# Two-layer gated cross-attention kernel: GpSimd's constants moved behind the first power, ScalarE's table loaded early, weight splits at slots -4 to -1

## The chip, the cores and the metric

One core of one Trainium2 chip runs the whole program in one launch. The metric is the device time of that core in microseconds (us), as a median of runs; beside it stands one profiled execution of the same program. Engines are called by their short names in the rows: PE is TensorE (PEld its weight loads), DVE is VectorE, ACT is ScalarE, POOL is GpSimd, SP is SyncE, which issues most DMAs.

## What is computed

The input is x, 16 batches of 112 rows of 256, and a context of 375 rows of 256 for each batch. Four blocks are added to x one after the other, each on the layer-normed x and scaled by the tanh of a gate:

- cross-attention with 16 heads of 64: a second layer norm with gamma and beta, `q = xn @ w_q`, `k, v = split(context @ w_kv)`, softmax over 375 keys, an output projection;
- a Fourier mixing with a sparse complex weight;
- cross-attention with one head of 256;
- a mixture of 16 experts, of which each row uses 4.

The change touches the beginning of the first block only: the norm of batch 0, its context, and the preparation of `w_kv`, a 256 x 2048 matrix whose left half makes keys and whose right half makes values.

## The kernel before

Products that need more than one pass of the fast matrix format are split: a matrix `a` is kept as a rounded high part and a low part `a - high`, and a product is made of three passes (high x high, high x low, low x high). This is done for the context (`ctxT_hi`, `ctxT_lo`), for the keys (`kx`, `k_low`), the values and for `w_kv` (`wkv_hi`, `wkv_lo`). `w_kv` lies raw in `stage_w` in four quarters: 0 and 1 for the keys of the first and the last four pairs of heads, 2 and 3 for the two halves of the values. ScalarE's `split(n)` (line 973) copies quarter n into the high part as soon as its DMA has landed (`ld_wkv[n]`), and then VectorE (quarters 0 and 2, line 1534) or GpSimd (quarters 1 and 3, line 955) takes the difference.

The work is ordered by hand in slots. Every engine's program is a loop over slots `g` from -10 on, and in each slot the engine does what is due there, in the order in which its loop lists it. A batch takes 16 slots. Batch 0 has its variance at slot -10 (VectorE) and the power -0.5 of it in the same slot (GpSimd, line 920), the normed rows at -8, their transposes (`x`) and the first context transposes (`c` 0) at -5, the second context transposes (`c` 1) at -4, queries (`q` 0) and the first keys (`k` 0) at -3, `k` 1 and the values `v` 0 at -1, the first scores and `v` 1 at slot 0, `k` 2 at slot 1, `v` 2 and the second scores at slot 2, `q` 1, `k` 3 and the first transposes of probabilities at slot 3. Projections share two banks of PSUM in turn: a projection waits until the one before last has been evicted by ScalarE and, where there is a low part, by VectorE (the waits under `if use >= 2`). Within a slot ScalarE does its splits first, then evictions of heads, then projections in their order; VectorE does its differences of `w_kv` first as well, then maxima, then the low parts; GpSimd does its differences late in its slot.

`AT_SPLIT` holds the slots of the four splits, by quarter:

```python
        AT_SPLIT = (-3, 1, -1, 3)
...
                if g in AT_SPLIT:
                    split(AT_SPLIT.index(g))
```

TensorE waits for the low part of quarter 0 ahead of `k` 0, of quarter 1 ahead of `k` 4 (slot 5), of quarter 2 ahead of `v` 0 and of quarter 3 ahead of `v` 3 (slot 6); SP waits for all four ahead of its slot 4, where it overwrites `stage_w`.

GpSimd's program begins, ahead of its loop, with two small DMAs (gamma and beta, line 769), three one-column fills, the identity matrix (`ident`: a fill and a select), and then constants for the mixture of experts: fills, iotas, casts, 120 one-column fills of `done_by` (line 797), two more selects, and last the eight one-column fills of the last column of `ctxT` (line 805). Three increments of `s_zero` mark the way: two guard GpSimd's own order, and the third tells VectorE (slot 0) and TensorE (`k` 0) that everything is written. TensorE waits for `s_ident` before its first slot. At slot -8 GpSimd scales gamma (line 933), after a wait for both small DMAs, and ScalarE waits for that at slot -5, before it evicts the transposes of the normed rows (line 984). At slot 2 GpSimd multiplies the gates into several rows (lines 936 to 944) after VectorE's product of two gates, and at slot 3 it scales the second pair of probabilities (line 928).

ScalarE's program begins with two DMAs for `w_q`, on its own queue. Its table of functions is loaded automatically ahead of its first function, which is line 984. SP's program begins with the DMAs of x and the context of batch 0, then the four quarters of `w_kv` in the order 0, 2, 1, 3, then fourteen small or broadcast ones.

Of the kernel before, what the change touches and what calls it, by code (L numbers as in the profile page):

```python
# [18 lines left out]
F32 = mybir.dt.float32  # L19
# [267 lines left out]
def program(nc, sb, event, sem, banks, ident, k_low, qx_lo, zeros, earlier, ones, seen, sel, tile_f, wkv, stage_w, tile_bufs,  # L287
# [5 lines left out]
    with scope:  # L293
# [120 lines left out]
        ld_dft = sem("ld_dft")  # L414
        s_ident = sem("s_ident")
        s_zero = sem("s_zero")
        s_low = sem("s_low")
        s_gates = sem("s_gates")
        s_rows = sem("s_rows")
# [133 lines left out]

        SETUP = (9, 10, 11, 12, 14, 15, 17)
        AT_GATES = 2
        AT_SPLIT = (-3, 1, -1, 3)
        AT_GW = 3 * KT


# [207 lines left out]
        def _(eng):  # L767
# [2 lines left out]
                              allow_slow_non_contiguous=True).then_inc(ld_ln, 16)  # L770
            for n, value in enumerate((-0.5, EPS, 1.5)):
                eng.memset(consts[:, n:n + 1], value)
            eng.memset(ident[:, :], 0.0).then_inc(s_ident, 1)
            eng.memset(earlier[:, :, :], 1.0).then_inc(s_zero, 1)
            eng.wait_ge(s_ident, 1)
            eng.affine_select(out=ident[:, :], in_=ident[:, :], compare_op=ALU.not_equal, fill=1.0,
                              base=0, pattern=[[-1, 128]], channel_multiplier=1).then_inc(s_ident, 1)
            eng.memset(ones[:, :], 1.0)
            eng.memset(b1_r[:, :].bitcast(F32), 0.0)
            eng.memset(sel[:, :].bitcast(F32), 0.0)  # L780
            eng.memset(before[:, :], 1.0)
            eng.memset(seen[:, :], 0.0)
            for c in range(TOPK):
                eng.memset(choice[:, c:c + 1], float(c))
            eng.iota(region_i[:, :], pattern=[[REGION, NE]], base=0, channel_multiplier=0)
            eng.iota(small_i[:, 0:NE], pattern=[[TILE, NE]], base=TILE, channel_multiplier=0)
            eng.iota(small_i[:, NE:2 * NE], pattern=[[REGION // TILE, NE]], base=0, channel_multiplier=0)
            eng.iota(small_i[:, 2 * NE:2 * NE + 1], pattern=[[0, 1]], base=0, channel_multiplier=1
                     ).then_inc(s_zero, 1)
            eng.wait_ge(s_zero, 2)  # L790
            eng.tensor_copy(region[:, :], region_i[:, :])
            eng.tensor_copy(steps[:, :], small_i[0:TQ, 0:NE])
            eng.tensor_copy(e_tiles[:, :], small_i[0:TQ, NE:2 * NE])
            eng.tensor_copy(tile_f[:, :], small_i[:, 2 * NE:2 * NE + 1])
            for n in range(YB):
                for j in range(12):
                    eng.memset(done_by[:, n, j:j + 1], float(n + YB * j))
            eng.affine_select(out=before[:, :], in_=before[:, :], compare_op=ALU.is_gt, fill=0.0,
                              base=0, pattern=[[1, TQ]], channel_multiplier=-1)
            eng.affine_select(out=earlier[:, :, :], in_=earlier[:, :, :], compare_op=ALU.is_gt, fill=0.0,  # L800
                              base=0, pattern=[[1, NE], [-1, NE]], channel_multiplier=0)
            for par in range(2):
                for k in range(KT):
                    for c in ctxT:
                        last = eng.memset(c[par][:, k, SK:SKE].bitcast(F32), 0.0)
            last.then_inc(s_zero, 1)

            def tail(g):

# [103 lines left out]
            for g in range(FIRST, LAST):  # L913
                if g == AT_BIAS:
                    eng.wait_ge(ld_b1, 32)
                    eng.dma_start(b1_r[0:2 * NE, :], b1_row[:, :]).then_inc(f_bias, 16)
                nx = due(g, AT_LN)
                if nx:
                    e_mv_h.wait_ge(eng, nx, 1)
                    e_rs_h.done(eng.tensor_tensor(ln_h[:, 9:10], ln_h[:, 8:9], consts[0:TQ, 0:1], ALU.pow))  # L920
                for k in SLOT_TILES.get(g - LAST_BODY, ()):
                    tile(k)
                tail(g)
                for p in range(NP):
                    st = due(g, AT_S[p] + 1)
                    if st:
                        e_rinv.wait_ge(eng, st, p + 1)
                        e_prob.done(eng.tensor_tensor(  # L928
                            prob[0:TQ, p % 2, :, :], prob[0:TQ, p % 2, :, :],
                            rinv[:, 2 * p:2 * p + 2].unsqueeze(2).broadcast_to([TQ, 2, SK]), ALU.mult))  # L930
                if g == AT_XN:
                    eng.wait_ge(ld_ln, 32)
                    eng.tensor_scalar(cols[:, GAMMA, :], cols[:, GAMMA, :], -0.5, None, ALU.mult
                                      ).then_inc(s_gamma, 1)
                if g == AT_GATES:
                    eng.wait_ge(s_gates, 2)
                    for n, c in enumerate((5, 2, 1)):
                        eng.tensor_scalar(rows[:, n, :], rows[:, n, :], gt[:, c:c + 1], None, ALU.mult)
                    eng.tensor_scalar(cols[:, RMS, :], cols[:, RMS, :], -0.5, None, ALU.mult)
                    eng.tensor_scalar(row_rms[:, :], row_rms[:, :], -0.5, None, ALU.mult)  # L940
                    eng.tensor_scalar(gt[:, 6:7], gt[:, 3:4], -0.5, None, ALU.mult)
                    eng.tensor_scalar(cols[:, BQ, :], cols[:, BQ, :], scale_1, None, ALU.mult
                                      ).then_inc(s_rows, 1)
                    eng.wait_ge(s_rows, 1)
                nx = due(g, AT_XB0)
                if nx:
                    e_x.wait_ge(eng, nx, 1)
                    e_tl_dve.wait_ge(eng, nx, 1, -1)
                    e_xb0.done(eng.tensor_tensor(xb0[:, :], x_in[:, nx.par, :], rows[0:TQ, 0, :],
                                                 ALU.add))  # L950
                tail_end(g)
                for n, turn in ((1, 3), (3, 4)):
                    if g == AT_SPLIT[n]:
                        eng.wait_ge(s_wkv, turn)
                        eng.tensor_tensor(w_kv_part(wkv_lo, n), w_kv_part(w_kv_in, n),
                                          w_kv_part(wkv_hi, n).bitcast(F32), ALU.subtract
                                          ).then_inc(s_wkv_lo[n], 1)
                lists(g)
# [4 lines left out]
        def _(eng):  # L963

            for n in range(2):
                eng.dma_start(wq[:, :, n * 512:(n + 1) * 512],
                              w_q.rearrange("(k p) n -> p k n", p=128)[:, :, n * 512:(n + 1) * 512]
                              ).then_inc(ld_wq[n], 16)

            def split(n):  # L970

# [624 lines left out]
        def _(eng):  # L1596
# [61 lines left out]
            def projection(step, kind, n):  # L1658
# [15 lines left out]
                if kind == "k" and n == 0:  # L1674
                    eng.wait_ge(kv_dve, KV_LO[use_of(step, "c", 1) + 1])
                    if step is ZERO:
                        eng.wait_ge(s_zero, 3)
                        eng.wait_ge(s_low, 1)
                if kind == "k" and n % 4 == 0 and step is ZERO:
                    eng.wait_ge(s_wkv_lo[n // 4], 1)  # L1680
# [317 lines left out]
```

## Time and profile before

| | us |
|---|---|
| median of 3 runs | 1131.77 |
| lowest, highest run | 1130.25, 1132.34 |
| the profiled execution, its own time | 1130.72 |
| its span, first to last instruction | 1129.0 |
| busy: TensorE | 1061.0 (94%) |
| busy: VectorE | 793.7 (70%) |
| busy: ScalarE | 714.1 (63%) |
| busy: GpSimd | 521.2 (46%) |

Busy time is an average over the whole span. The change concerns its first 45 us, so the views that matter are those of that stretch: the timeline of each engine, the DMAs issued there, and the windows with the granted clock.

### The profile page before, as it was taken

To read this page: it belongs to the slowest core of one execution; us is meant where nothing else is said; L and a number is where in the kernel's file an instruction comes from. 1 tells how busy PE (TensorE), PEld (TensorE's weight loads), DVE (VectorE), ACT (ScalarE), POOL (GpSimd) and SP (SyncE) were. 2 spreads that over 40 slices of the span, in tenths; PEclk is the share of its full clock that TensorE was granted. 3 is DMA by queue.
4 is the path that set the end of the run, shared out by engine and by line. 5 is a ranking of instruction groups with operands and counts; after the bars stand their busy time and mean duration, and the time that the engine had idled before them with its cause. 6 is when DMAs were issued, how large, how long until landed. Compare 5 with 4: busy or idle time off the path is not lost. (4 is left out here: it accounts for less than half of the span.)

```text
span 1129.0 us, 22472 instructions
## 1 busy us (share of the span) xinstructions
PE 1061.0 (94%) x7105; PEld 968.6 (86%) x7105; DVE 793.7 (70%) x1998; ACT 714.1 (63%) x1836; POOL 521.2 (46%) x745
## 2 busy tenths in 40 slices
PE   4899999999999999999999999999998778989996
PEld 3789989999989999898999999989997668979984
DVE  3555786868687777777776868787776765766665
ACT  2655767676767667676767676766765535646650
POOL 3522345454445546354545454554643314564451
PEclk9999999999999999999999999999998969999997
DMA  6232122222323232321222222222123512355369
GB/s 176 69 109 78 47 50 69 58 67 55 82 59 80 52 85 56 77 65 50 65 61 65 51 71 52 63 55 67 45 49 87 186 43 87 108 160 161 135 208 286
DMA packets 77570, 98.47 MB, mean 87 GB/s; under 512 B 14460, under 2 KB 69374, under 8 KB 77201
## 3 DMA queue, kind: packets, MB, share of 16 engines
q1 hardware_dynamic: 68064, 79.04, 26.4%
q0 software_dynamic: 8848, 16.96, 4.3%
q8 instruction: 61, 1.00, 0.4%
q10 hardware_dynamic: 544, 1.05, 0.3%
q14 instruction: 53, 0.43, 0.1%
HBM read 44.08 MB, written 23.03 MB: 59 GB/s over the span
## 5 line engine op out<-in xcount | busy, mean ns | idle before, releaser
L928 POOL TENSOR_TENSOR prob<-prob,rinv 112x750 f32<-112x750 f32 x128 | 184.2, 1439 | 301.3 <-DVE rinv L1556 301.1
L1014 ACT ACTIVATE prob<-ps_s,negmax 112x375 f32<-112x375 f32 x256 | 144.7, 570 | 200.1 <-DVE negmax L1551 196.0
L1654 PE MATMUL ps_kv<-ctxT_hi,wkv 128*128 128x376 f32 x512 | 138.2, 351 | 2.0 <-DVE v_lo L1232 1.3
L1563 DVE TENSOR_TENSOR pT_lo<-ps_pt,pT_hi 125x672 fp32r<-125x672 f32 x128 | 108.5, 847 | 27.9 <-ACT pT_hi L1121 27.8
L1551 DVE TENSOR_REDUCE negmax<-ps_s 112x2 f32<-112x750 f32 x128 | 118.8, 928 | 1.7 <-PE ps_s L1900 1.6
L1654 PE MATMUL ps_kv<-wkv,ctxT_hi 128*125 128x512 f32 x384 | 111.7, 413 | 4.5 <-DVE k_low L1228 2.9
L1232 DVE TENSOR_TENSOR v_lo<-ps_kv,v_hi 125x512 fp32r<-125x512 f32 x96 | 66.0, 688 | 65.7 <-ACT v_hi L1004 62.5
L1909 PE MATMUL ps_pt<-ident,prob 112*125 112x112 f32 x768 | 104.0, 272 | 2.9 <-POOL prob L928 2.9
L887 POOL DMA_INDIRECT places<-ysb,place_i x72 | 71.2, 989 | 73.8 <-ACT ysb L1087 61.6
L1228 DVE TENSOR_TENSOR k_low<-ps_kv,kx 128x376 fp32r<-128x376 f32 x128 | 70.0, 547 | 47.7 <-issue 36.4
L1121 ACT ACTIVATE pT_hi<-ps_pt 125x672 fp32r<-125x672 f32 x128 | 93.6, 732 | 6.7 <-PE ps_pt L1909 1.0
L1909 PEld LDWEIGHTS ps_pt<-ident,prob 112*125 112x125 f32 x768 | 94.2, 189 | 3.4 <-POOL prob L928 3.4
L1900 PE MATMUL ps_s<-kx,qx_hi 128*112 128x376 f32 x256 | 94.7, 370 | 0.4 <-ACT prob L1014 0.4
L1654 PEld LDWEIGHTS ps_kv<-ctxT_hi,wkv 128*128 128x128 f32 x512 | 87.4, 190 | 5.5 <-issue 1.2
L1900 PE MATMUL ps_s<-kx,qx_lo 128*112 128x376 f32 x256 | 86.1, 336 | 0.0
L1654 PEld LDWEIGHTS ps_kv<-wkv,ctxT_hi 128*125 128x125 f32 x384 | 67.0, 188 | 17.0 <-ACT v_hi L1004 5.4
L1514 DVE TENSOR_TENSOR tT_lo<-ps_s,tT_hi 128x512 fp32r<-128x512 f32 (+1 forms) x76 | 50.3, 662 | 42.8 <-ACT tT_hi L1075 41.7
L1942 PE MATMUL ps_ot<-pT_hi,v_hi 125*128 125x224 f32 x384 | 73.9, 301 | 0.8 <-issue 0.5
L863 POOL DMA_INDIRECT entries<-entry,at x64 | 61.8, 965 | 23.4 <-issue 15.1
L1001 ACT ACTIVATE kx<-ps_kv 128x376 fp32r<-128x376 f32 x128 | 62.0, 484 | 15.1 <-PE ps_kv L1654 11.0
L1109 ACT ACTIVATE oT<-ps_ot 64x112 f32<-64x112 f32 x256 | 65.3, 255 | 8.0 <-PE ps_ot L1942 6.5
L867 POOL DMA_INDIRECT rows_by_expert<-row,at x64 | 59.8, 934 | 19.5 <-issue 19.5
(304 smaller groups left out, 2728.3 us busy)
## 6 DMA issues: line engine op xcount, KB each, us to landing
kx<-k_low SPq DMA_DIRECT2D x256, 94.0 KB, 2.1
xg<-rows_by_expert SPq DMA_DIRECT2D x72, 128.0 KB, 2.1
qx_hi<-qx_hi SPq DMA_DIRECT2D x64, 112.0 KB, 2.2
zb<-places SPq DMA_DIRECT2D x16, 448.0 KB, 14.1
ctx_in<-in_ctx SPq DMA_DIRECT2D x16, 375.0 KB
stage_w<-in_L_ffn_mlp_w SPq DMA_DIRECT2D x16, 256.0 KB, 4.3
arena<-in_L_ffn_mlp_w SPq DMA_DIRECT2D x16, 256.0 KB, 6.0
stage_w<-in_L_xattn_w_kv SPq DMA_DIRECT2D x4, 512.0 KB, 12.1
```

What stands on the lines that cost most here:

```text
L887: eng.indirect_dma_start(places[:, :], bass.IndirectOffsetOnAxis(place_i[:, n:n + 1], 0), ysb[:, j % YB, :], None).then_inc(f_z[j % YB], 16)
L928: e_prob.done(eng.tensor_tensor(prob[0:TQ, p % 2, :, :], prob[0:TQ, p % 2, :, :], rinv[:, 2 * p:2 * p + 2].unsqueeze(2).broadcast_to([TQ, ...
L1014: e_exp.done(eng.activation(prob[0:TQ, p % 2, half, :], S[0:TQ, half, 0:SK], ACT.Exp, bias=negmax[:, h:h + 1], accum_out=rowsum[:, h:h + 1]))
L1121: e_pt_hi.done(eng.activation(pT_hi[:, :, :, :].rearrange("p h k t -> p h (k t)"), PT[0:KEYT, :, 0:NKEY * TQ], ACT.Copy))
L1228: ins = eng.tensor_tensor(k_low[:, n % 2, :], bank[:, 0:SKE], kx[:, n, 0, :].bitcast(F32), ALU.subtract)
L1232: ins = eng.tensor_tensor(v_lo[0:KEYT, n % NKEY, at], bank[0:KEYT, :], v_hi[0:KEYT, n % NKEY, at].bitcast(F32), ALU.subtract)
L1551: e_max.done(eng.tensor_reduce(negmax[:, 2 * p:2 * p + 2], S[0:TQ, :, 0:SK], AX.X, ALU.max, negate=True))
L1563: e_pt_lo.done(eng.tensor_tensor(pT_lo[:, :, :, :].rearrange("p h k t -> p h (k t)"), PT[0:KEYT, :, 0:NKEY * TQ], pT_hi[:, :, :, :].bitcas ...
L1654: last = eng.matmul(out_, lhs(i, k), rhs(j, k), start=(n == 1), stop=(n == KT * len(PASSES)))
L1900: last = eng.matmul(S[0:TQ, half, 0:SKE], qx[n][:, half, p, :], kx[:, p, half, :], start=(n == 0), stop=(n == 1))
L1909: last = eng.transpose(PT[0:KEYT, half, k * TQ:(k + 1) * TQ], prob[0:TQ, p % 2, half, k * KEYT:(k + 1) * KEYT], ident[0:TQ, 0:TQ])
L1942: last = eng.matmul(OT[:, 0:2 * TQ].rearrange("p (h t) -> p h t", t=TQ), vv[i][0:KEYT, k, p * 128:(p + 1) * 128], pT[j][:, :, k, :], start ...
```

## The change

Three things, by the diff:

- GpSimd: the fills of the last column of `ctxT` and the identity come first, with a semaphore of their own for the former (`s_ends`). All other constants go into a function `constants()`, called once at slot -8, behind the scaling of gamma, which itself stands behind the power of batch 0. The third increment of `s_zero` moves to the last constant.
- ScalarE: ahead of its loop it waits for the identity and runs one activation, 112 x 1, into a column of `rowsum` that is overwritten later; so the table is loaded there.
- The four splits stand at slots -4 (quarter 0), -3 (quarter 2), -2 (quarter 1) and -1 (quarter 3), on ScalarE and on the engine that takes the difference alike.

```diff
+        s_ends = sem("s_ends")
...
-        AT_SPLIT = (-3, 1, -1, 3)
+        AT_SPLIT = (-4, -2, -3, -1)
...
             for n, value in enumerate((-0.5, EPS, 1.5)):
                 eng.memset(consts[:, n:n + 1], value)
-            eng.memset(ident[:, :], 0.0).then_inc(s_ident, 1)
-            eng.memset(earlier[:, :, :], 1.0).then_inc(s_zero, 1)
-            eng.wait_ge(s_ident, 1)
-            eng.affine_select(out=ident[:, :], in_=ident[:, :], compare_op=ALU.not_equal, fill=1.0,
-                              base=0, pattern=[[-1, 128]], channel_multiplier=1).then_inc(s_ident, 1)
-            eng.memset(ones[:, :], 1.0)
...
             for par in range(2):
                 for k in range(KT):
                     for c in ctxT:
                         last = eng.memset(c[par][:, k, SK:SKE].bitcast(F32), 0.0)
-            last.then_inc(s_zero, 1)
+            last.then_inc(s_ends, 1)
+            eng.memset(ident[:, :], 0.0).then_inc(s_ident, 1)
+            eng.wait_ge(s_ident, 1)
+            eng.affine_select(out=ident[:, :], in_=ident[:, :], compare_op=ALU.not_equal, fill=1.0,
+                              base=0, pattern=[[-1, 128]], channel_multiplier=1).then_inc(s_ident, 1)
+            def constants():
+
+                eng.memset(earlier[:, :, :], 1.0).then_inc(s_zero, 1)
+                eng.memset(ones[:, :], 1.0)
...
+                for n in range(YB):
+                    for j in range(12):
+                        eng.memset(done_by[:, n, j:j + 1], float(n + YB * j))
...
+                eng.affine_select(out=earlier[:, :, :], in_=earlier[:, :, :], compare_op=ALU.is_gt, fill=0.0,
+                                  base=0, pattern=[[1, NE], [-1, NE]], channel_multiplier=0).then_inc(s_zero, 1)
...
                     eng.tensor_scalar(cols[:, GAMMA, :], cols[:, GAMMA, :], -0.5, None, ALU.mult
                                       ).then_inc(s_gamma, 1)
+                    constants()
...
+            eng.wait_ge(s_ident, 2)
+            eng.activation(rowsum[:, 0:1], ident[0:TQ, 0:1], ACT.Identity)
...
                     if step is ZERO:
-                        eng.wait_ge(s_zero, 3)
+                        eng.wait_ge(s_ends, 1)
                         eng.wait_ge(s_low, 1)
```

## Rows read from the trace of the kernel before

**Rows 1.** The page's slices: TensorE's busy tenths in 40 equal parts of the span.

```profile
PE   4899999999999999999999999999998778989996
```

**Rows 2.** Timeline, 0 to 20 us: start, length, engine, line, operation [idle before <-releaser].

```profile
2.30 0.77 POOL L769 DMA_DIRECT2D cols<-in_L_xattn_ln_beta  x1
...
4.54 0.15 DVE L1259 TENSOR_SCALAR ln_h<-ln_h 112x1 f32<-112x1 f32 x1
...
5.75 4.01 POOL L797 MEMSET done_by<- 112x1 f32 x120
...
10.70 0.57 POOL L920 TENSOR_TENSOR ln_h<-ln_h,consts 112x1 f32<-112x1 f32 x1
...
12.72 0.83 PE L1730 MATMUL ps_kv<-ident,ctx_in 125*128 125x125 f32 x3
13.03 1.28 ACT L984 ACT_TABLE_LOAD   x1 [13.03 <-PE ps_kv L1690]
...
15.59 0.55 DVE L1214 TENSOR_TENSOR ctxT_lo<-ps_kv,ctxT_hi 128x375 fp32r<-128x375 f32 x1 [3.42 <-ACT ctxT_hi L993]
...
16.29 3.73 PE L1737 MATMUL ps_kv<-xnT,wq 128*128 128x112 f32 x16 [0.24 <-DVE ctxT_lo L1214]
...
19.69 0.97 PE L1654 MATMUL ps_kv<-ctxT_hi,wkv 128*128 128x376 f32 x2
```

**Rows 3.** DMA, 0 to 10.8 us: packets by size; ScalarE's queue (packets, MB, share).

```profile
DMA packets 1596, 2.49 MB, mean 230 GB/s; under 512 B 140, under 2 KB 627, under 8 KB 1596
...
q10 hardware_dynamic: 544, 1.05, 29.4%
```

**Rows 4.** DMA issues of the first 60 us: queue, count, KB each, us to landing.

```profile
cols<-in_L_xattn_ln_beta POOLq DMA_DIRECT2D x1, 1.0 KB, 6.9
...
stage_w<-in_L_xattn_w_kv SPq DMA_DIRECT2D x1, 512.0 KB, 11.4
...
kx<-k_low SPq DMA_DIRECT2D x14, 94.0 KB, 2.1
```

**Rows 5.** Tile `stage_w`, 0 to 45 us: ns min/median/max, first and last start.

```profile
L605 SPq DMA_DIRECT2D stage_w<-in_L_xattn_w_kv x4: 464/701/1861, 1.7 to 4.7; - x4
L973 ACT ACTIVATE wkv<-stage_w x4: 1048/1055/1062, 16.5 to 37.1; 128x1024 fp32r<-128x1024 f32 x4
L1534 DVE TENSOR_TENSOR wkv<-stage_w,wkv x2: 1226/1226/1226, 17.5 to 23.9; 128x1024 fp32r<-128x1024 f32 x2
L955 POOL TENSOR_TENSOR wkv<-stage_w,wkv x2: 2357/2368/2378, 34.5 to 44.6; 128x1024 fp32r<-128x1024 f32 x2
...
DMA to landing us min/median/max: 11.4/12.1/12.8
```

**Rows 6.** Timeline, 20 to 33 us.

```profile
20.05 1.09 ACT L997 ACTIVATE qx_hi<-ps_kv 64x448 fp32r<-64x448 f32 x2 [2.53 <-PE ps_kv L1737]
...
21.24 1.26 DVE L1220 SCALAR_TENSOR_TENSOR qx_lo<-ps_kv,qx_hi 64x448 fp32r<-64x448 f32 x2 [2.47 <-ACT qx_hi L997]
21.89 0.48 ACT L1001 ACTIVATE kx<-ps_kv 128x376 fp32r<-128x376 f32 x1 [0.75 <-PE ps_kv L1654]
...
22.64 0.58 PE L1654 MATMUL ps_kv<-ctxT_hi,wkv 128*128 128x376 f32 x2 [0.79 <-DVE qx_lo L1220]
...
25.13 2.07 PE L1654 MATMUL ps_kv<-wkv,ctxT_hi 128*125 128x512 f32 x4 [1.23 <-DVE wkv L1534]
...
28.09 0.60 ACT L1004 ACTIVATE v_hi<-ps_kv 125x512 fp32r<-125x512 f32 x1 [3.18 <-PE ps_kv L1654]
...
30.44 0.57 ACT L1014 ACTIVATE prob<-ps_s,negmax 112x375 f32<-112x375 f32 x1 [1.75 <-DVE negmax L1551]
...
32.03 1.06 ACT L973 ACTIVATE wkv<-stage_w 128x1024 fp32r<-128x1024 f32 x1
```

**Rows 7.** Timeline of TensorE at the second transposes of probabilities.

```profile
43.97 0.91 PE L1909 MATMUL ps_pt<-ident,prob 112*125 112x112 f32 x6 [2.88 <-POOL prob L928]
```

**Rows 8.** Windows: PE, PEld, DVE, ACT, POOL busy; granted clock, DMA share, GB/s.

```profile
26.00:27.00 1.00, 1.00 (x3) 0.71 (x3) 0.00 (x0) 0.00 (x0) 0.00 (x0) 0.50 0.30 65
```

More of the change, by code:

```diff
@@ L772, in _ @@
                 eng.memset(consts[:, n:n + 1], value)
-            eng.memset(ident[:, :], 0.0).then_inc(s_ident, 1)
-            eng.memset(earlier[:, :, :], 1.0).then_inc(s_zero, 1)
-            eng.wait_ge(s_ident, 1)
-            eng.affine_select(out=ident[:, :], in_=ident[:, :], compare_op=ALU.not_equal, fill=1.0,
-                              base=0, pattern=[[-1, 128]], channel_multiplier=1).then_inc(s_ident, 1)
-            eng.memset(ones[:, :], 1.0)
[L779 to L801, printed above, removed]
             for par in range(2):
@@ L805, in _ @@
                         last = eng.memset(c[par][:, k, SK:SKE].bitcast(F32), 0.0)
-            last.then_inc(s_zero, 1)
+            last.then_inc(s_ends, 1)
[6 more added lines that the diff above has]
+                eng.memset(ones[:, :], 1.0)
+                eng.memset(b1_r[:, :].bitcast(F32), 0.0)
+                eng.memset(sel[:, :].bitcast(F32), 0.0)
+                eng.memset(before[:, :], 1.0)
+                eng.memset(seen[:, :], 0.0)
+                for c in range(TOPK):
+                    eng.memset(choice[:, c:c + 1], float(c))
+                eng.iota(region_i[:, :], pattern=[[REGION, NE]], base=0, channel_multiplier=0)
+                eng.iota(small_i[:, 0:NE], pattern=[[TILE, NE]], base=TILE, channel_multiplier=0)
+                eng.iota(small_i[:, NE:2 * NE], pattern=[[REGION // TILE, NE]], base=0, channel_multiplier=0)
+                eng.iota(small_i[:, 2 * NE:2 * NE + 1], pattern=[[0, 1]], base=0, channel_multiplier=1
+                         ).then_inc(s_zero, 1)
+                eng.wait_ge(s_zero, 2)
+                eng.tensor_copy(region[:, :], region_i[:, :])
+                eng.tensor_copy(steps[:, :], small_i[0:TQ, 0:NE])
+                eng.tensor_copy(e_tiles[:, :], small_i[0:TQ, NE:2 * NE])
+                eng.tensor_copy(tile_f[:, :], small_i[:, 2 * NE:2 * NE + 1])
+                for n in range(YB):
+                    for j in range(12):
+                        eng.memset(done_by[:, n, j:j + 1], float(n + YB * j))
+                eng.affine_select(out=before[:, :], in_=before[:, :], compare_op=ALU.is_gt, fill=0.0,
+                                  base=0, pattern=[[1, TQ]], channel_multiplier=-1)
+                eng.affine_select(out=earlier[:, :, :], in_=earlier[:, :, :], compare_op=ALU.is_gt, fill=0.0,
+                                  base=0, pattern=[[1, NE], [-1, NE]], channel_multiplier=0).then_inc(s_zero, 1)
             def tail(g):
```

## The prediction

> **What bounds the kernel now.** I read the page's slices of engine occupancy first: there TensorE is at nine tenths in nearly every slice but the first, where it has four [rows 1]. So the body is bound by TensorE, and whatever brings the body forward should be kept to the end; the only cheap idle time is the head. Then I read the head's timeline, engine by engine. VectorE has the variance of batch 0 at 4.69 us, but GpSimd, which must raise it to the power -0.5, is still writing constants, 120 one-column fills of `done_by` among them (4.01 us), and reaches the power at 10.70. From there a chain runs: normed rows, their transposes, ScalarE's table load of 1.28 us behind them at 13.03, the query projection at 16.29, the first keys (k0) at 19.69 [rows 2].
>
> The DMA view says what would be late next. The context of batch 0 is 375 rows of 1 KB, behind 112 such rows of x. By 10.8 us, 627 packets are under 2 KB and 140 of them under 512 B: the other 487 are exactly 112 + 375, so the context is in at about 10.8, not earlier, and I take 11.0 for its semaphore. The second queue has moved both halves of w_q by then (544 packets) [rows 3]. The first quarter of the key and value weights lands 11.4 us after its issue at 1.7, at 13.1; the last was issued at 4.7 and lands by 17.5 at the latest. ln_beta, issued at 2.30, lands at 9.2 [rows 2, 4, 5]. None of this moves with the change.
>
> **Part 1, constants behind the power.** In front of the power stay two small DMA issues, three fills, the eight one-column fills of the context's ends and the identity with its select. The eight fills add 0.27 at the pace of `done_by` (4.01 for 120), so I estimate the end of this list near 4.3, and the power runs as soon as the variance is there, at 4.75. From power to the end of the row transposes took 2.33 us (10.70 to 13.03), so they end near 7.1, six microseconds earlier [rows 2]. Most of that is not kept. GpSimd now meets the wait for gamma and beta before the constants, and ScalarE needs gamma: 9.2 instead of long past. The context's transposes wait for 11.0. The constants themselves took less than the 7.6 us between the second DMA issue and the power (3.07 to 10.70); put behind the scaling of gamma at 9.6 they end by 17.2 at the latest; their first reader on VectorE is at slot 0, near 24, so I cost them at nothing; were they not over by then, each microsecond would go onto the first softmax.
>
> **Part 2, the table.** ScalarE waits for the identity (4.3), loads its table and runs one 112x1 activation, over by 6 us in a stretch in which it had nothing to do. It takes 1.28 us off the chain [rows 2]. But with the context at 11.0 that step is no longer what ends last: its gain is inside the following sum and I count none separately.
>
> **Part 3, splits earlier.** ScalarE's four copies take 1.05 us each, VectorE's two differences 1.23, GpSimd's two 2.36 to 2.38 [rows 5]. I rebuild the order with these durations.
>
> - Context: first transposes 11.0 to 11.9 (0.83 for three), evicted 12.45, low part 0.55, done 13.05. The query projection waits for this bank: 13.1, and the first keys can follow 3.40 later (16.29 to 19.69), at 16.5 [rows 2].
> - ScalarE's split of quarter 0 now stands ahead of the second context eviction and waits for 13.1: done 14.2, eviction 14.7, VectorE's difference to 15.5, the low part of the context 16.05. So k0 starts at 16.5 rather than 19.69: **-3.2** [rows 2, 5]. Price of the new wait: none as long as quarter 0 lands by 13.5.
> - Queries: evicted 16.9 to 18.0, low part 18.1 to 19.35 (1.09 and 1.26). k0's two evictions at 18.75 to 19.75. The second keys (k1) wait for the query's low part: 19.4 against 22.64, still -3.2. Both remaining ScalarE splits now stand between k0's and k1's evictions: 19.75 to 21.85, then k1's own to 22.85 [rows 5, 6].
> - Values: before, v0 waited 1.23 us for VectorE's difference of quarter 2, which came behind k0. Now that difference is done at 17.3, and v0 follows k1's six matmuls (some 1.3 us at the pace of 22.64) at 20.75, against 25.13. The evicted v0 was at 28.09 and the first exponent at 30.44, 2.35 later [rows 6]. Now the eviction waits for the later of ScalarE (22.85) and v0. With TensorE at full clock v0 takes half of its old 2.96 us (25.13 to 28.09) and is over by 22.3, the eviction at 22.9 and the exponent at 25.25: **-5.2** in all. The shift of k0 by DMA, 2.1 us to landing, has arrived by 23.1 [rows 4] and is not last.
> - ScalarE's third split, 1.06 us at 32.03, stood between v1's and k2's evictions, on the way to the second row maximum [rows 6]. It is gone from there. That is worth 1.06 if nothing else ends as late, nothing if VectorE's work covers it all; the first is nearer, since ScalarE ran without a pause there: **-0.8**. The fourth split at slot 3 lies behind the second exponent, and what came next on that path was GpSimd's gate products: 0.
> - GpSimd's differences move to 20.9 to 25.6, before the first probabilities, which follow the exponents of 25.25, so nothing waits for them; SP's wait for them goes too, and held only loads needed later: 0.
>
> **Sum.** -5.2 - 0.8 = -6.0 us when the second transposes of probabilities start, 43.97 before, 38.0 after; their 2.88 us wait for GpSimd stays [rows 7]. From there TensorE is the bound [rows 1], and I let the whole shift through. The profiled execution took 1130.72 us (span 1129.0): 1124.7. It lies 1.05 under the median of the three runs, so against the median 1131.77 - 6.0 = **1125.8**.
>
> **The clock, row against rule.** Before, TensorE's granted clock stood at 0.50, the 1.2 GHz level, from 26 to 27 us, after the engine had been idle 0.79 us before k1 and 1.23 before v0 [rows 6, 8]. The sum takes the gap before v0 as gone and so the full clock. The Trainium skill, "TensorE: Matmul & The Clock Gate", section "Part 1: The HAM clock gate", says that an engine that has idled falls back to half its clock, and that the moment of the change differs from run to run; the fall at 25 agrees. By that rule the new head, in which TensorE stops from 7.1 to 11.0 and again before k1, may run slow just where full speed is counted: rival 1.
>
> **Rivals.**
> 1. *Half clock through k1 and v0.* k0's pairs took 0.97 us and k1's 0.58 [rows 2, 6], so k1's six matmuls cost 1.2 more and v0 starts at 21.9; at its old 2.96 us it ends at 24.9, and the exponent comes at 27.25, 2.0 later: 1127.8. Against it: one gap less. The skill's rule above is this rival. Chance 0.15.
> 2. *Context later than counted.* The trace's other bound is its first use, 12.72 [rows 2]. Everything from k0 on would come 1.6 us later: 1127.4. For it: no row gives the semaphore. Against: the packet count. Chance 0.06.
> 3. *Faster still.* TensorE already at full clock in q0 and k0: k0 starts 0.45 earlier and lasts 1.2 less; some 1.5 us: 1124.3. Chance 0.07.
> 4. *The shift is swallowed.* GpSimd's gate products ahead of the second probabilities turn out to hang on a load rather than on VectorE's gate product, and the 2.88 us wait [rows 7] grows by what was won: 1130 to 1132. Chance 0.05. No row shows such a load late.
> 5. *Slower.* ScalarE now meets the wait for quarter 0 before the second context eviction, and everything queues behind it. Beyond 13.5 each microsecond of that landing goes straight into k0. The change turns into a loss once quarter 0 lands after 19.5; at 22.5, twice its present delay, the kernel takes 1134.8. Against: the four landings lie within 11.4 to 12.8 us of issue [rows 5], and no queue is touched. Chance 0.03. That the early activation fails to bring the table is possible too, but then the load falls into ScalarE's idle time before 9.2 anyhow.
>
> **How the numbers follow.** My forecast, 5 to 7 us faster, has 0.64. Rivals 1 to 3 are faster too, together 0.28; rival 4 is no change (0.2% is 2.3 us, about what this kernel's measurement can tell), 0.05; rival 5 slower, 0.03. The range runs from 1123.6 (rival 3 and half a microsecond of the runs' own spread of 2.1) to 1128.8 (rival 1 with 1.0 of that spread); it leaves out rivals 4 and 5 and the tails.
>
> **What would show it.** In the new profile: the power near 4.75; a table load near 4.3; the context's first transposes waiting for a DMA until about 11; ScalarE's first split at 13.1; k0 at 16.5, v0 near 20.8, the first exponent near 25.3; the second probability transposes near 38 with about 2.9 us idle before them. I am wrong if the context's transposes start well before or after 11, if k1 or v0 run at 1.2 GHz, or if the distance won by 38 us is not there at the end.

## The result and the profile after

The changed kernel took 1127.18 us as the median of 20 runs (1123.89 to 1132.05), the kernel before 1131.0 in the same set (1127.0 to 1134.2): a ratio of 0.9971, 95% interval 0.9959 to 0.9984. The profiled execution took 1126.56 us, span 1124.8 (before: 1130.72 and 1129.0). It is faster, as forecast and inside the range, but by 3.8 us and not by 6; a second timing of the same two kernels gave 3.3.

The page's slices of TensorE still show a low first slice and nines behind it [rows 1]:

```profile
PE   4899999999999999999999999999998778989995
```

The timeline of the first 20 us (start, length, engine, line, operation, idle before and what ended it) answers to [rows 2]:

```profile
1.81 1.28 ACT L976 ACT_TABLE_LOAD   x1 [1.81 <-issue]
...
4.86 0.57 POOL L923 TENSOR_TENSOR ln_h<-ln_h,consts 112x1 f32<-112x1 f32 x1 [0.73 <-DVE ln_h L1267]
...
9.41 0.24 POOL L936 TENSOR_SCALAR cols<-cols 128x2 f32<-128x2 f32 x1 [3.98 <-DMA cols<-in_L_xattn_ln_beta]
...
11.44 1.51 PE L1738 MATMUL ps_kv<-ident,ctx_in 125*128 125x125 f32 x6 [4.36 <-DMA ctx_in<-in_ctx]
...
12.36 0.48 ACT L1001 ACTIVATE ctxT_hi<-ps_kv 128x375 fp32r<-128x375 f32 x1 [1.83 <-PE ps_kv L1738]
12.74 1.05 ACT L981 ACTIVATE wkv<-stage_w 128x1024 fp32r<-128x1024 f32 x1
...
13.65 3.61 PE L1745 MATMUL ps_kv<-xnT,wq 128*128 128x112 f32 x16 [0.70 <-DVE ctxT_lo L1222]
...
15.65 1.12 POOL L806 TENSOR_SCALAR_AFFINE_SELECT before<-before 112x112 f32<-112x112 f32 x1
...
17.03 0.59 PE L1662 MATMUL ps_kv<-ctxT_hi,wkv 128*128 128x376 f32 x2
```

The power no longer waits for constants, and DMA is what ends the idle times: beta ends GpSimd's, the context ends TensorE's. The first split (12.74) waits for nothing; the rival that made the change a loss needed a landing after 19.5.

The timeline from 20 to 33 us answers to [rows 6], and TensorE's row at the second transposes of probabilities to [rows 7]:

```profile
20.42 4.74 POOL L959 TENSOR_TENSOR wkv<-stage_w,wkv 128x1024 fp32r<-128x1024 f32 x2 [3.18 <-ACT wkv L981]
...
20.99 1.09 PE L1662 MATMUL ps_kv<-wkv,ctxT_hi 128*125 128x512 f32 x4
...
22.58 0.60 ACT L1012 ACTIVATE v_hi<-ps_kv 125x512 fp32r<-125x512 f32 x1 [0.29 <-PE ps_kv L1662]
...
23.89 1.30 DVE L1548 TENSOR_TENSOR sel<-ident 32x16 fp32r<-32x16 f32 x1
...
25.11 0.92 DVE L1559 TENSOR_REDUCE negmax<-ps_s 112x2 f32<-112x750 f32 x1
...
26.07 0.57 ACT L1022 ACTIVATE prob<-ps_s,negmax 112x375 f32<-112x375 f32 x1 [2.89 <-DVE negmax L1559]
```

```profile
38.65 0.91 PE L1917 MATMUL ps_pt<-ident,prob 112*125 112x112 f32 x6 [2.91 <-POOL prob L931]
```

Values are evicted when forecast (22.58 for 22.9), although k0 started 0.5 us late: its first pair of products took 0.59 us here and 0.97 in [rows 2], so its eviction was not late. What was not forecast stands right behind: VectorE's addition of a 32x16 selector takes 1.30 us. It starts inside GpSimd's differences and ends at 25.19, and these end at 20.42 + 4.74 = 25.16. The row maximum comes behind it, so the exponent is at 26.07 for the 25.25 forecast, and the transposes are at 38.65 for 38.0.

The forecast let that distance through to the end. In these two traces the distance first grows and then shrinks. The windows of the changed kernel (busy time of PE, PEld, DVE, ACT, POOL; then granted clock, DMA share, GB/s), and the row maxima on both sides of the place, of the kernel before (L1551) and the changed one (L1559):

```profile
64.00:65.00 1.00, 1.00 (x9) 0.97 (x9) 0.87 (x5) 0.00 (x0) 0.00 (x0) 0.90 0.00 0
...
66.00:67.00 1.00, 1.00 (x7) 1.00 (x6) 0.00 (x0) 0.26 (x1) 1.00 (x1) 0.50 0.00 0
...
68.00:69.00 1.00, 1.00 (x10) 1.00 (x9) 0.62 (x1) 0.00 (x0) 0.00 (x0) 0.90 0.00 0
```

```profile
67.62 0.93 DVE L1551 TENSOR_REDUCE negmax<-ps_s 112x2 f32<-112x750 f32 x1
...
76.93 0.93 DVE L1551 TENSOR_REDUCE negmax<-ps_s 112x2 f32<-112x750 f32 x1
```

```profile
61.44 0.93 DVE L1559 TENSOR_REDUCE negmax<-ps_s 112x2 f32<-112x750 f32 x1
...
72.38 0.93 DVE L1559 TENSOR_REDUCE negmax<-ps_s 112x2 f32<-112x750 f32 x1
```

From 64.8 to 68.2 us TensorE is granted 0.50, the 1.2 GHz level, though busy all through; shortly before, from 61.58 to 63.91, it ran products of one column. The kernel before ran the same products, at 67.75 to 70.09, and no fall followed. The changed kernel is 6.18 us ahead at the first of these row maxima and 4.55 at the second. The kernel before was at half clock elsewhere, at 25.1 to 28.5 [rows 8] and 45.5 to 49.0 us, and at full clock here. So the 6.18 is read at a point where the kernel before had had two such stretches and the changed one none: it is more than the edit had won.

### The profile page after: what moved, and what is told of

It is laid out like the page before. It is cut to its first block and busy times, and to the rows that moved or that the text cites. A ratio compares the mean times of both kernels' runs of the same rounds, so it can differ in the third digit from the quotient of the medians.

```text
span 1124.8 us, 22473 instructions
## 1 busy us (share of the span) xinstructions
PE 1057.7 (94%) x7105; PEld 967.9 (86%) x7105; DVE 794.4 (71%) x1998; ACT 713.3 (63%) x1837; POOL 521.2 (46%) x745
## 5 line engine op out<-in xcount | busy, mean ns | idle before, releaser
L1559 DVE TENSOR_REDUCE negmax<-ps_s 112x2 f32<-112x750 f32 x128 | 118.8, 928 | 1.7 <-PE ps_s L1908 1.6
L1095 ACT ACTIVATE ysb<-ps_ot,weight 128x256 f32<-128x256 f32 x72 | 34.1, 473 | 55.6 <-issue 46.0
```

Source lines behind the costliest of these rows:

```text
L1559: e_max.done(eng.tensor_reduce(negmax[:, 2 * p:2 * p + 2], S[0:TQ, :, 0:SK], AX.X, ALU.max, negate=True))
```

## The experiments

**One part alone, and one part taken away.** The edits, against the changed kernel for the first and third, against the kernel before for the second:

```diff
 constants only
-        AT_SPLIT = (-4, -2, -3, -1)
+        AT_SPLIT = (-3, 1, -1, 3)
-            eng.wait_ge(s_ident, 2)
-            eng.activation(rowsum[:, 0:1], ident[0:TQ, 0:1], ACT.Identity)
 splits only
-        AT_SPLIT = (-3, 1, -1, 3)
+        AT_SPLIT = (-4, -2, -3, -1)
 no early table
-            eng.wait_ge(s_ident, 2)
-            eng.activation(rowsum[:, 0:1], ident[0:TQ, 0:1], ACT.Identity)
```

> The changed kernel with the four splits back at slots -3, 1, -1, 3 and without the early activation; only the constants stand behind the power. Theory (the move of the constants carries the gain, the context's landing near 11.4 us caps it, the early splits add little): k0 starts near 17.0 as with the whole change, v0 near 21.7 because quarter 2's difference comes behind k0 again, VectorE's small addition for the expert selector is short again (about 0.15 us, GpSimd idle beside it), the first exponent comes at 25.8, and the third split costs the second maximum some 0.8, so that the second transposes of probabilities start near 39.2, 4.8 us before the kernel before's 43.97. Ratio to the kernel before 0.9955 to 0.9975. Rival (the early splits carry the gain): the second transposes start after 41.5, and the ratio is above 0.9985.

> The kernel before with only the splits at slots -4, -3, -2, -1; constants ahead of the power, table loaded late. Theory: the power stays at 10.7, k0 stays near 19.7, v0 comes at 23.9 instead of 25.1 because quarter 2's difference no longer follows k0, but VectorE's small addition at slot 0 now stands beside GpSimd's two differences and is held up until one of them ends (more than 1 us instead of 0.15), so the first maximum comes 0.5 to 1 us earlier and the second transposes of probabilities 1 to 2 us earlier than 43.97. Ratio 0.998 to 1.0. Rival (the splits carry the gain): second transposes at or before 41, ratio below 0.9975.

> The changed kernel without the early activation: constants behind the power and early splits as they are. Theory (the table's 1.28 us lie in ScalarE's wait for gamma and for the context, landing near 9.4 and 11.4): the load starts near 9.5 and ends near 10.8, the transposed normed rows are evicted by 11.7, the first context eviction still comes at 12.4, k0 at 17.0, the second transposes of probabilities at 38.7 within 0.3; the time is that of the whole change within 0.15%. Rival (the early table is a part of the gain of its own): k0 and the second transposes 1.0 to 1.3 us later, the ratio to the kernel before 0.001 higher than that of the whole change.

Measured: constants only 1128.53 us, ratio 0.9978 (0.9964 to 0.9992); splits only 1130.82, 0.9995 (0.998 to 1.0009); no early table 1127.39, 0.9975 (0.9957 to 0.9993). The constants carry what can be measured. With the table loaded late the time is the same, as expected. The splits alone bring 2.37 us at the second transposes against the first trace of the kernel before (1 to 2 were expected) and nothing in the time. The three transposes came at 40.47, 41.60 and 40.01; 39.2 and 38.7 had been expected of the first and the third. In the timeline without the early table:

```profile
10.03 1.28 ACT L990 ACT_TABLE_LOAD   x1 [10.03 <-POOL cols L936]
...
12.02 1.51 PE L1736 MATMUL ps_kv<-ident,ctx_in 125*128 125x125 f32 x6 [4.99 <-DMA ctx_in<-in_ctx]
...
16.01 1.74 DVE L1540 TENSOR_TENSOR wkv<-stage_w,wkv 128x1024 fp32r<-128x1024 f32 x1
...
17.64 0.97 PE L1660 MATMUL ps_kv<-ctxT_hi,wkv 128*128 128x376 f32 x2
...
18.41 0.83 PE L1660 MATMUL ps_kv<-ctxT_lo,wkv 128*128 128x376 f32 x2
...
19.75 0.48 ACT L1007 ACTIVATE kx<-ps_kv 128x376 fp32r<-128x376 f32 x1 [0.67 <-PE ps_kv L1660]
...
21.76 4.74 POOL L959 TENSOR_TENSOR wkv<-stage_w,wkv 128x1024 fp32r<-128x1024 f32 x2 [5.06 <-ACT wkv L979]
...
24.96 1.57 DVE L1546 TENSOR_TENSOR sel<-ident 32x16 fp32r<-32x16 f32 x1
```

The transposes are 1.36 us later than in the changed kernel, and the rows show where it comes from. The context landed 0.58 us later. Then k0's three pairs of products took 0.97, 0.83 and 0.68 us for 0.59, 0.51 and 0.51, some 0.7 more, so that their eviction is 1.34 late (19.75 for 18.41). ScalarE's last two copies follow that eviction, GpSimd's differences wait for the copies, the addition ends with the differences, and the row maximum comes behind it, each as late. VectorE's difference of 1.74 us instead of 1.22, beside GpSimd's select, is not on this chain: v0, which needs it, runs behind k1 without a wait. The table's load is over before the context is there. With the constants only, the slower pace held through k1, and the row maximum came at 25.98; so its distance to the changed kernel is not the value of the splits and the table alone. Where GpSimd's differences stand elsewhere (constants only), the addition is short again:

```profile
25.89 0.15 DVE L1546 TENSOR_TENSOR sel<-ident 32x16 fp32r<-32x16 f32 x1
```

**The selector's addition.** First it was moved into GpSimd's constants, then it was left on VectorE but written with one operand:

```diff
 selector on GpSimd
-                    eng.tensor_tensor(sel[...], ident[0:2 * NE, 0:NE], ident[0:2 * NE, NE:2 * NE], ALU.add)
...
                 eng.wait_ge(s_zero, 2)
+                eng.wait_ge(s_ident, 2)
+                eng.tensor_tensor(sel[...], ident[0:2 * NE, 0:NE], ident[0:2 * NE, NE:2 * NE], ALU.add)
 one operand
-                    eng.tensor_tensor(sel[...], ident[0:2 * NE, 0:NE], ident[0:2 * NE, NE:2 * NE], ALU.add)
+                    eng.tensor_reduce(sel[...], ident[0:2 * NE, 0:2 * NE].rearrange("p (a n) -> p n a", a=2),
+                                      AX.X, ALU.add)
```

> The changed kernel with the one small addition for the expert selector (32 x 16, both inputs in SBUF) moved from VectorE's slot 0 into GpSimd's constants. With the change it took 1.30 us instead of 0.15 on VectorE, from 23.89 to 25.19, beside GpSimd's two differences of 20.42 to 25.16, right ahead of the first row maximum. Theory (VectorE's operation with two inputs in SBUF is held while GpSimd's difference runs): the first maximum starts at 24.0 instead of 25.11, the first exponent at 25.0 instead of 26.07, the second transposes of probabilities near 37.6 instead of 38.65, and the time falls by about 1 us, some 0.001 of it. Rival (VectorE was held by something else, for example by a wait for the constants or for the scores, and its first maximum will be held as well): the first maximum stays at 25.1 and nothing changes.

On GpSimd VectorE is no longer held, and the head comes forward by half of what was expected: row maximum at 24.54 for 24.0, transposes at 38.10 for 37.6. k0 was at the slower pace again, its eviction at 19.04 for 18.41. The time did not come forward: 1131.18 us, ratio 0.9997 (0.9982 to 1.0012). More than was won is lost again in the batches, which take 52.95 us each instead of 52.59. The slip sits at one place of each batch. The low part of the queries, first in the changed kernel, then with the selector on GpSimd:

```profile
235.18 1.26 DVE L1228 SCALAR_TENSOR_TENSOR qx_lo<-ps_kv,qx_hi 64x448 fp32r<-64x448 f32 x2 [0.19 <-ACT qx_hi L1005]
```

```profile
234.56 1.25 DVE L1231 SCALAR_TENSOR_TENSOR qx_lo<-ps_kv,qx_hi 64x448 fp32r<-64x448 f32 x2 [0.53 <-ACT qx_hi L1008]
```

VectorE comes 0.34 us late to a result that is ready, and everything behind it is late by as much. Either its stream, shorter by one instruction, does it, or GpSimd's, longer by one, or the head being that early. The next run separates the head from the streams.

> The changed kernel with the selector's addition at slot 0 written as a sum over one viewed operand: VectorE then reads one SBUF operand instead of two, at the same place, behind the same waits, and its stream keeps its length. Theory (the 1.30 us of that addition are a wait for the SBUF port while GpSimd's difference runs, and an instruction with one SBUF operand doesn't take part): the addition takes 0.2 to 0.4 us, the first row maximum starts near 24.2 to 24.5 instead of 25.11, the second transposes of probabilities near 37.8 instead of 38.65, the time is 0.8 us under the changed kernel's. Rival (whatever VectorE does on SBUF beside that difference waits for it): it still takes 1.3 and nothing moves. For the 0.35 us that each later batch lost when the addition was moved to GpSimd: if that came from VectorE's stream being shorter by an instruction, batches take 52.59 here; if it came from the first batch being that early, 52.95.

With one operand (1126.53 us, 0.9966, 0.9949 to 0.9984):

```profile
18.14 0.83 PE L1664 MATMUL ps_kv<-ctxT_lo,wkv 128*128 128x376 f32 x2
...
21.64 4.74 POOL L959 TENSOR_TENSOR wkv<-stage_w,wkv 128x1024 fp32r<-128x1024 f32 x2 [4.08 <-ACT wkv L981]
...
22.34 1.74 PE L1664 MATMUL ps_kv<-wkv,ctxT_hi 128*125 128x512 f32 x4
...
25.90 0.17 DVE L1549 TENSOR_REDUCE sel<-ident 32x16 fp32r<-32x32 f32 x1
25.99 0.92 DVE L1561 TENSOR_REDUCE negmax<-ps_s 112x2 f32<-112x750 f32 x1
```

The selector takes 0.17 us in the middle of GpSimd's differences (21.64 to 26.38), as the port theory wants it. Batches take 52.6 again, two of them 0.2 to 0.4 more. The expected 24.2 for the row maximum was missed, for another reason: in this execution pairs of key products took 0.83 us instead of 0.51 and the four products of v0 1.74 instead of 1.09, which is rival 1 of the prediction. A second trace of the same kernel:

> The changed kernel with the one-operand selector once more, for an execution in which the first keys and values don't run at half clock: in the last one pairs of key products took 0.83 us and v0 2.3 us, and the first row maximum came at 25.99. Theory: without that, the selector 0.17 us, the first row maximum at 24.2 to 24.5, the exponent at 25.2 to 25.5, the second transposes of probabilities at 37.8 to 38.1, the values of the prediction. Rival (the half clock there comes with this variant): 25.99 again.

```profile
20.25 4.75 POOL L959 TENSOR_TENSOR wkv<-stage_w,wkv 128x1024 fp32r<-128x1024 f32 x2 [3.17 <-ACT wkv L981]
23.73 0.17 DVE L1549 TENSOR_REDUCE sel<-ident 32x16 fp32r<-32x32 f32 x1
23.91 0.94 DVE L1561 TENSOR_REDUCE negmax<-ps_s 112x2 f32<-112x750 f32 x1
24.89 0.57 ACT L1022 ACTIVATE prob<-ps_s,negmax 112x375 f32<-112x375 f32 x1 [1.87 <-DVE negmax L1561]
...
37.48 1.60 PE L1919 MATMUL ps_pt<-ident,prob 112*125 112x112 f32 x6 [2.92 <-POOL prob L931]
```

With these products at the faster pace the exponent comes at 24.89 and the transposes at 37.48, each 1.2 us earlier than in the changed kernel, and 0.4 and 0.5 ahead of the prediction.

**Other executions of the same two kernels.** Nothing was edited.

> The changed kernel itself, nothing altered, for a second trace of it. Theory (stretches of 3 us at half clock fall in other places from one execution to the next, and shift the whole rest when they come): the second transposes of probabilities start at 38.3 to 39.0 as before, the positions of the half clock differ from 64.9 to 68.3 us, and the shift against the kernel before is 5 to 6 us up to the first such stretch. Rival (the stretch belongs to this head's timing): half clock again at 64.9 to 68.3, behind the one-column products.

> The changed kernel, nothing altered, beside the same runs of the kernel before as the others of this set, for a direct comparison. Theory: 1126.5 to 1128, ratio 0.996 to 0.998; the second transposes of probabilities at 38.4 to 39.3 in the trace, and the stretch at half clock once more in a place of its own, as the three traces of one kernel then show.

> The kernel before, nothing altered, for a second trace. Theory: the power at 10.7, the first row maximum at 29 to 30, the second transposes of probabilities at 43 to 45, the batches 52.6 us; the half-clock stretches not at 25 to 28.5 and 45.4 to 48.9 us in this execution. Rival (they belong to this kernel's idle times): the same places to half a microsecond.

The second timing gave 1128.45 us against 1131.72, ratio 0.9975 (0.9959 to 0.9991). Its trace has the half clock at 64.7 to 68.1 us, as the first one, so there the rival held; the other trace of the changed kernel has it elsewhere. Its windows:

```profile
39.00:40.00 1.00, 1.00 (x5) 1.00 (x6) 0.00 (x0) 0.00 (x0) 1.00 (x2) 0.50 0.98 272
...
42.00:43.00 1.00, 1.00 (x5) 0.97 (x5) 0.26 (x1) 0.46 (x1) 0.00 (x0) 0.50 0.00 0
...
65.00:66.00 1.00, 1.00 (x11) 1.00 (x11) 0.00 (x0) 1.00 (x4) 0.00 (x0) 1.00 0.05 17
```

And the kernel before, its timeline around v0 and its windows:

```profile
24.79 1.19 PE L1654 MATMUL ps_kv<-wkv,ctxT_hi 128*125 128x512 f32 x4 [0.86 <-DVE wkv L1534]
...
27.80 0.15 DVE L1540 TENSOR_TENSOR sel<-ident 32x16 fp32r<-32x16 f32 x1
...
28.84 0.58 ACT L1014 ACTIVATE prob<-ps_s,negmax 112x375 f32<-112x375 f32 x1 [1.75 <-DVE negmax L1551]
```

```profile
26.00:27.00 1.00, 1.00 (x7) 0.88 (x6) 0.00 (x0) 0.51 (x1) 0.00 (x0) 1.00 0.25 54
...
45.00:46.00 1.00, 1.00 (x5) 0.98 (x5) 0.63 (x1) 0.08 (x1) 1.00 (x2) 0.50 0.00 0
```

The gap ahead of v0 is there, and TensorE is at full clock all the same: v0's products take 1.19 us, not 2.07 as in [rows 6], and the first exponent comes at 28.84, not 30.44. So 1.60 us of the distance that the change seemed to have to win belongs to one execution, not to the kernel. This trace pays later, at 41.4 to 48.2 us. It also settles the splits: alone they had brought the exponent to 29.02, no earlier than here, and the transposes to 41.60, 0.77 us earlier and not 2.37. The third row maximum, the last one before either kernel is granted the half clock, stands at 39.97 in this trace (L1551) and at 35.88 in the first trace of the changed kernel (L1559), 4.09 earlier:

```profile
39.97 0.93 DVE L1551 TENSOR_REDUCE negmax<-ps_s 112x2 f32<-112x750 f32 x1
```

```profile
35.88 0.93 DVE L1559 TENSOR_REDUCE negmax<-ps_s 112x2 f32<-112x750 f32 x1
```

In numbers, over the traces:

| | before | before again | changed | again (first) | again (second) | one operand, second trace |
|---|---|---|---|---|---|---|
| first exponent | 30.44 | 28.84 | 26.07 | 26.40 | 26.04 | 24.89 |
| second transposes | 43.97 | 42.37 | 38.65 | 39.00 | 38.64 | 37.48 |
| half clock, 25 to 80 us | 6.8 | 6.8 | 3.4 | 6.8 | 3.4 | 6.8 |
| first row maximum of the last batch | 826.27 | 825.89 | 822.07 | 823.25 | 821.76 | 822.60 |
| span | 1129.0 | 1130.2 | 1124.8 | 1125.7 | 1125.5 | 1125.3 |

The third row is the sum over the windows of a microsecond of what is missing to 1.00, times two. In the fourth the mean of the three traces of the changed kernel is 822.36 and that of the two of before 826.08: 3.7 us, which is what the timings say. The third row bears on the fourth: where the changed kernel had 6.8 us at half clock too, the distance to the two traces of before is 3.0 and 2.6 us; where it had 3.4, it is 3.8 to 4.5. The timings themselves do not owe their gain to the clock: over the runs of the second one the mean granted clock was 0.9724 in the changed kernel and 0.9744 in the kernel before.

**What bounds the head now.** The loads of w_q went to SP's queue, behind quarters 0 and 3; then gamma and beta to ScalarE's queue, with the selector of one operand; then three column loads as well:

```diff
 context first: SP's queue, in the loop over quarters
                 load(w_kv_part(w_kv_in, n), w_kv_part(wide(w_kv), n), ld_wkv[n])
+                if n in (0, 3):
+                    load(wq[:, :, n // 3 * 512:(n // 3 + 1) * 512], wide(w_q)[...], ld_wq[n // 3])
 context, gamma, selector: ScalarE's queue
+            for n, c in ((GAMMA, ln_gamma), (BETA, ln_beta)):
+                eng.dma_start(cols[:, n, :], ...)
 columns on ScalarE as well
+            for n, c in ((BQ, bq1), (BK, bk1), (RMS, rms_scale)):
+                eng.dma_start(cols[:, n, :], ...)
```

> The changed kernel with the two loads of w_q moved from ScalarE's queue onto SP's, behind quarter 0 and quarter 3 of the key and value weights. Theory (with the power out of the way, the head is bound by the landing of the context, which shares the 16 DMA engines with w_q): the context's first transposes start at 5 to 8 us instead of 11.4, the query projection near 11.5 instead of 13.65, behind gamma, the second transposes of probabilities near 36.5 instead of 38.65, time 1125. Rival one (the context's 375 rows of 1 KB need their time on their own queue whatever else runs): context stays at 11.4, nothing moves. Rival two (the load that was moved back is late itself): the query projection waits for w_q beyond 13.65 and the head gets longer.

> All of it together: w_q behind the context, gamma and beta loaded from ScalarE's queue, the selector with one operand. Theory (gamma's landing is what stands next to the context's): gamma is scaled at 6 to 9 us instead of 9.4, the query projection starts at 9 to 11, the second transposes of probabilities at 35 to 36.5, time 1123 to 1125. Rival (the weights' first quarter at 12.7 us is next, with the split ahead of the second context eviction): the first keys start at 16 whatever is done to gamma and context, the transposes at 37.5, time 1126.

> The kernel with context, gamma and one-operand selector, and the three column loads (bq, bk, scale) moved from SP's queue to ScalarE's as well. In the trace of the kernel without this last step the first scores started at 22.27 us behind a wait of 2.77 us for the copies of the high queries and low keys, which SP issued only from 17.57 us on, being busy with vector loads until then; the three took 2.96 us of it. Theory (SP's queue of issues is what is late next): the copies are issued from 14.6 to 16 us, the first scores start at 20 to 20.6, the first row maximum near 21.5 instead of 23.2, the time is 1.5 us below that kernel's 1124.35. Rival (five small loads ahead of ScalarE's table load and of gamma's landing make the head late): gamma is scaled later than 7.05 and the query projection starts after 10.5; nothing is won. Measured over five rounds against the kernel before.

Measured: 1124.67 us (0.9955, 0.9933 to 0.9978), 1124.35 (0.9944, 0.9926 to 0.9963), 1123.04 (0.9927, 0.9899 to 0.9954). TensorE's timeline with the context first:

```profile
8.39 0.89 PE L1737 MATMUL ps_kv<-ident,ctx_in 125*128 125x125 f32 x3 [2.06 <-DMA ctx_in<-in_ctx]
...
22.31 0.40 PE L1907 MATMUL ps_s<-kx,qx_hi 128*112 128x376 f32 x1 [1.34 <-DMA kx<-k_low]
```

The context is there 3 us earlier, as it should be if it shared the DMA engines with w_q, though 0.4 us later than the latest expected, 8. But the scores now wait for copies that SP issues late, and the transposes are at 37.23, not at 36.5. With gamma early too (scaled at 7.05) they are at 36.78 (expected: 35 to 36.5): the scores start where they did, at 22.27. The rival with quarter 0 was wrong: keys started at 13.89. With three loads off SP's queue, the copies are issued from 16.60 instead of 17.57, not from 14.6 to 16, since the loads left behind took longer; the scores start at 21.05, later than the 20 to 20.6 expected, and the transposes at 35.57. Both signs of the rival were there, gamma scaled at 7.23 and the query projection at 10.90, but not the loss that it foretold. In the timings this last kernel beats the kernel before and the changed one, the latter by 5.4 us in the same set, with intervals that do not meet.

## Why the prediction was right in sign and wrong in size

- **Order of landings, part 1 and the first keys.** Right in order, and 0.2 to 0.6 us late: context 11.44 for 11.0, query projection 13.65 for 13.1, k0 17.03 for 16.5, v0 20.99 for 20.75. The lateness begins with the context's landing, the one number that was taken from a packet count [rows 3].
- **Constants behind the power at nothing.** Right for the first softmax; but GpSimd's select at their end, 1.12 us for 0.28 in the kernel before, and VectorE's differences now meet. It cost the head nothing that the traces show.
- **Table at 0.** Right. The load came at 1.81, ahead of the wait for the identity, and not near 4.3.
- **GpSimd's differences at 0.** This step missed a part. They were said to hold up nothing since the first probabilities follow them; but the selector's addition at slot 0 stands beside them and was in no term. 1.30 us for 0.15. The Trainium skill, "SBUF — State Buffer", section "Who interferes with whom", says that an instruction of VectorE with two SBUF inputs and one of GpSimd that reads SBUF lock each other out for the whole instruction, and that a reduction does not take part on this chip; the traces agree, with 1.30, 1.50, 1.51 and 1.57 us for two operands, each ending 0.03 us behind GpSimd's difference, and 0.17 for one. That it costs time in the end is not shown: with one operand the ratio is 0.9966, next to 0.9971. At the second transposes the head came 0.65 us behind the forecast, and with one operand, in the second trace, 0.5 ahead of it.
- **The -5.2 at the first exponent.** This is the term that was mis-sized. It took the gap before v0 as the cause of the half clock and counted its end as won, some 1.5 us. The kernel before, run again, has the gap and not the half clock. Against that trace the exponent is 2.8 us earlier, not 5.2. Taken off the sum of 6.0, the 1.60 us of that one execution and the 0.65 of the step above leave 3.75; the timings say 3.8 and 3.3. In the two traces of the kernel before the clock falls at 25.1 and at 41.4 us. The Trainium skill, "TensorE: Matmul & The Clock Gate", section "Part 1: The HAM clock gate", says of the change to the full clock that its moment differs from run to run; the traces agree, as far as the pace of products tells it: k0's last pair took 0.77 us in the first trace of the kernel before and 0.51 in the second.
- **-0.8 for the third split.** Right: between the first and the second row maximum the lead grew from 4.37 to 5.32.
- **"I let the whole shift through."** This held, of the shift that was really won. Against the second trace of the kernel before the lead is 2.78 us at the first row maximum, 3.73 at the second, 4.09 at the third and 3.82 at 822.07. Against the first trace it was 6.18 at 61.44, near the forecast, 4.55 behind the half clock at 64.8 to 68.2 and 4.20 at 822.07; but those 6.18 held two stretches at half clock of that execution, so their closeness to 6.0 is luck, and what goes at 64.8 is a part of them. The prediction had named "the distance won by 38 us is not there at the end" as a sign of being wrong: against the first trace 5.32 had been won there, and 4.2 is left in the span.
- **The range and the rivals.** The forecast of 5 to 7 us was missed; the time lies in the range since the range reached up to rival 1, at 4.0 us faster. That was luck, as rival 1's mechanism, k1 and v0 at half clock, is in none of the three traces of the changed kernel. By the pace of the products it is in the first trace with one operand, where the row maximum came 2.08 later than in the second (0.5 of that stood already when the query projection started). Rival 3 came in part, with k0 at the faster pace. Rival 4 did not: the wait before the second transposes is 2.91 us for 2.88. By its own words the range begins at 1123.8 and not at 1123.6.
- **What stays open:** what decides where the half clock falls, and how much of the lead is left at the end. Between the first two traces it stood at 2.65 us for much of the stage of the experts and was 4.2 in the span; the three traces of the changed kernel end 1124.8 to 1125.7. No run held the clock still.

## What to carry to other kernels

Before a stretch at half clock is counted as the price of a gap that an edit closes, take a second trace of the kernel before: here 1.6 us of a head of 30 came and went without any edit. When work of GpSimd is moved, list VectorE's instructions with two SBUF operands that will stand beside it, the tiny ones too: they last as long as what they meet. And where one wait of a head is removed, the landings and the queue of issues behind it are worth as much as the edit itself: here w_q behind the context, five small loads on another queue and the selector with one operand brought 5.4 us more.

## What the runs showed of the hardware that had not been expected

- Half clock within the first 80 us came to 3.4 or 6.8 us in sum in every trace, in places that differ between executions of one kernel. A single stretch of 3.4 took 1.63 us of the lead. It can begin while TensorE is busy without a gap (64.8 us in the changed kernel).
- The column of the granted clock does not show all of it. In the first trace with one operand, pairs of key products took 0.83 us instead of 0.51, and the window says 1.00. The pace of the first products rose at another moment in each kernel and execution, ahead of k0 at 17.03 us in the first trace of the changed kernel and behind 22.34 in this one:

```profile
21.00:22.00 1.00, 1.00 (x4) 1.00 (x4) 0.27 (x1) 1.00 (x2) 0.36 (x1) 1.00 0.19 43
```

- With one addition less in VectorE's stream, one instruction of every batch started 0.34 us later, and a batch took 52.95 us for 52.59. With the addition rewritten in its place batches took 52.6, also in kernels whose heads were earlier still, so the early head is not the cause. That it is the length of VectorE's stream fits and was not tried by itself; GpSimd's stream was one instruction longer there as well.
